# Routing and first transposes drawn forward in a fused attention and mixture-of-experts kernel: residual loads, one-hot table, first expert rows

**Trace summary.** The page is one execution under the profiler, slowest core; times in us unless marked ns, Lnnn a source line. Parts: engine busy times, 40 slices in busy tenths (PEclk is TensorE's granted clock), DMA queues, the critical chain, the costliest instruction groups (busy, mean ns, idle before and its releaser), DMA issues.

```text
span 859.6 us, 21563 instructions
## 1 busy us (share of the span) xinstructions
PE 707.2 (82%) x6874; PEld 553.4 (64%) x6875; DVE 467.4 (54%) x1600; ACT 408.8 (48%) x1128; POOL 417.6 (49%) x429
## 2 busy tenths in 40 slices
PE   1689887998685746765837999999999999999984
PEld 0456665666353523443525888888888888888763
DVE  5788786777787776667541333333333333443321
ACT  4668787777463443344403444444444444444331
POOL 5656676666453342233411455555555555544432
PEclk9989999899787887768657999999999999999998
DMA  7134333333212121111112344444444444443331
GB/s 251 37 101 149 111 100 99 100 115 102 74 39 69 43 53 53 50 38 37 51 29 50 68 75 76 74 75 74 74 78 78 76 76 80 76 75 58 54 56 19
DMA packets 87991, 64.26 MB, mean 75 GB/s; under 512 B 54675, under 2 KB 81556, under 8 KB 87924
## 3 DMA queue, kind: packets, MB, share of 16 engines
q1 hardware_dynamic: 73204, 43.69, 18.7%
q0 software_dynamic: 13632, 18.91, 14.2%
q10 hardware_dynamic: 1088, 0.79, 0.3%
HBM read 36.08 MB, written 17.96 MB: 63 GB/s over the span
## 4 chain that ended last, share of the span: by engine, by line
SPq 38%; issue 23%; POOL 19%; PE 9%; DMA 7%; DVE 3%; ACT 1%; POOLq 0%; DVEq 0%
SPq L687 37%; DMA xb<-x 6%; PE bank L283 5%; POOL stage L836 3%; POOL w1l L838 3%; PE bank L1197 3%; POOL w2l L838 3%; POOL xb L829 2%; POOL ke L816 1%; POOL cum L827 1%; POOL rows L743 1%; POOL atl L823 1%; SPq L655 1%; DMA w1h<-x 0%; DVE w1h L1237 0%
## 5 line engine op out<-in xcount | busy, mean ns | idle before, releaser
L283 PE MATMUL bank<-stage,w1h 128*128 128x256 f16 (+1 forms) x1248 | 198.8, 266 | 16.1 <-DMA stage<-xin 12.6
L283 PE MATMUL bank<-stage,w1l 128*128 128x256 f16 (+1 forms) x624 | 164.4, 266 | 0.0
L1197 PE MATMUL bank<-w2h,pt 128*128 x568 | 154.9, 273 | 5.9 <-issue 4.7
L1197 PE MATMUL bank<-w2l,pt 128*128 x568 | 154.8, 273 | 0.0
L1197 PE MATMUL bank<-w2h,spare 128*128 x568 | 154.8, 273 | 0.0
L283 PEld LDWEIGHTS bank<-stage,w1h 128*128 x1248 | 115.1, 99 | 36.4 <-issue 18.7
L1019 ACT ACTIVATE pt<-ss 128x512 f16<-128x512 f32 (+1 forms) x78 | 41.8, 583 | 168.7 <-PE bank L1197 164.1
L823 POOL TENSOR_TENSOR atl<-attn,ath 128x128 f16<-128x128 f32 x32 | 13.8, 432 | 179.4 <-ACT ath L955 179.4
L871 POOL DMA_INDIRECT out<-attn,rows_to x35 | 61.8, 1766 | 72.5 <-DMA out<-attn,rows_to 47.4
L871 POOL DMA_INDIRECT out<-res,rows_to x36 | 59.8, 1660 | 71.4 <-DMA stage<-rows 50.7
L1285 DVE CUSTOM_DVE_ANT_0 ss<-bank,causal 128x256 f32<-128x256 f32 x128 | 46.7, 421 | 52.6 <-PE bank L1059 52.6
(11 more groups left out here) (249 smaller groups left out, 1714.2 us busy)
## 6 DMA issues: line engine op xcount, KB each, us to landing
stage<-w1c SPq DMA_DIRECT2D x16, 512.0 KB, 3.7
stage<-w2c SPq DMA_DIRECT2D x16, 512.0 KB, 3.6
xb<-x SPq DMA_DIRECT2D x32, 128.0 KB, 3.5
out<-res SPq DMA_DIRECT2D x32, 128.0 KB, 2.8
stage<-xin SPq DMA_TRANSPOSE x144
stage<-rows SPq DMA_TRANSPOSE x140
w1h<-x SPq DMA_DIRECT2D x8, 256.0 KB, 4.5
xin<-x SPq DMA_DIRECT2D x16, 128.0 KB, 3.5
```

The costliest lines, as they stand in the source:

```text
L283: ins = pe.matmul(dst, lhs(a, k), rhs(c, k), start=(n == 0), stop=(n == len(terms) - 1))
L1197: ins = pe.matmul(bY[h][:, 0:D], (hh, hl)[a][:, f, h * P:(h + 1) * P], (w2h, w2l)[c][:, DS(which * (FC * D) + f * D, D)], start=(f == a == ...
```

**Old kernel.**

- median of three runs: 864.01 us (861.52 to 864.52)
- the profiled execution, its own time: 861.36 us
- its span: 859.6 us
- mean granted TensorE clock over it: 0.908
- PE, DVE, ACT, POOL busy: 82%, 54%, 48%, 49%
- steps 3 to 17 (weight halves for tile 3 to tile 17): 70.9 to 207.8 us
- steps 18 to 31: 216.2 to 420.8 us
- first of SyncE's transposes (L687): 442.85 us

**Computes.**

```python
xn = layernorm(x)                                   # x: [2, 2048, 256] f32
q, k, v = xn @ Wq, xn @ Wk, xn @ Wv                 # 16 heads of 16
# heads 0..3: softmax attention over windows of 128 that look back one window, causal
# heads 4..15: causal linear attention, running context in blocks of 64
attn = concat(local, linear) @ Wo + bo
scores = xn @ router_w.T                            # 8 experts, top 2, softmax of the two scores
for e in range(8):
    ffn += gelu(xn @ w1[e].T) @ w2[e].T * weight_e  # width 1024
out = x + attn + ffn
```

**Modification.** Four things move, and the arithmetic stays as it was. SyncE loads the residual rows of a tile one step earlier, in step tile+1 and not tile+2. The routing's stages are put in fewer steps: both picks in step 18, totals and blocks in step 19, weights, ranks and slots in step 20, and the one-hots in steps 21 to 28 (they were in 23 to 30). The table matmul of a batch and the addition of its result come two steps after its one-hots and not one, so in steps 23 to 30 (24 to 31 before). The gathers of the first rows are issued in step 30 (31 before). The first two groups of transposes are put into SyncE's steps 31 and 32; they stood behind all its steps.

```diff
-        (COPIED, SECOND, TOTALS, RANKS, SLOTS, HOT) = (SCORED, SCORED + 1, SCORED + 2, SCORED + 3, SCORED + 4, SCORED + 5)
-        TABLE = HOT + BATCHES
+        COPIED, TOTALS, RANKS, HOT = SCORED, SCORED + 1, SCORED + 2, SCORED + 3
+        TABLE = HOT + 1 + BATCHES
...
 # SyncE, step
-                    if t.has(-2):
-                        b = t.row(-2)
-                        t.wait(s["res_in"], -4)
-                        sp.dma_start(xb[b][:], x[DS(t.first_row(-2), P), :]).then_inc(xb_loaded[b], 16)
+                    if t.has(-1):
+                        b = t.row(-1)
+                        t.wait(s["res_in"], -3)
+                        sp.dma_start(xb[b][:], x[DS(t.first_row(-1), P), :]).then_inc(xb_loaded[b], 16)
...
+                    if t.t in (NT - 1, NT):
+                        turn_early(t.t - NT + 1)
...
                 def turn_rows(i, m):
                     if isinstance(i, int) and i == 0:
-                        turn_early(m)
                         return
...
 # GpSimd: route_reset in step COPIED (was SECOND); ScalarE: route_act in step TOTALS (was SECOND)
...
 # TensorE and VectorE, step
-                    if HOT < t.t <= HOT + BATCHES:
-                        route_table(pe, t.t - HOT - 1)
+                    if HOT + 1 < t.t <= TABLE:
+                        route_table(pe, t.t - HOT - 2)
...
-                        if HOT < t.t <= HOT + BATCHES:
-                            route_sum(dve, t.t - HOT - 1)
+                        if HOT + 1 < t.t <= TABLE:
+                            route_sum(dve, t.t - HOT - 2)
...
 # VectorE, end of step
                     if t.t == COPIED:
                         route_first(dve)
-                    if t.t == SECOND:
                         route_second(dve)
                     if t.t == TOTALS:
+                        route_blocks(dve)
+                    if t.t == RANKS:
                         route_weights(dve)
-                    if t.t == RANKS:
-                        route_blocks(dve)
-                    if t.t == SLOTS:
                         route_slots(dve)
...
-                    if t.t == TABLE + 1:
+                    if t.t == NT:
                         route_experts(dve)
```

More of the change, by code:

```diff
@@ L839, in step @@
                                            ALU.subtract).then_inc(s["stage_lo"], 1)
-                    if t.t == SECOND:
+                    if t.t == COPIED:
                         route_reset(pool)
@@ L991, in step @@
                                        scale=UN_XW).then_inc(s["v_in"], 1)
-                    if t.t == SECOND:
+                    if t.t == TOTALS:
                         route_act(act)
```

**After the run.** Run time went down by 6.4%.

| | before | changed |
|---|---|---|
| median | 862.92 us (861.52 to 864.52, 4 runs) | 807.37 us (806.94 to 808.07, 4 runs) |
| ratio of times | | 0.9356, 95% interval 0.9335 to 0.9378 |
| span of the profiled execution | 859.6 us | 806.3 us |
| granted TensorE clock, mean | 0.908 | 0.928 |

Both spans can be cut at the same places: GpSimd's low weight half (L838 before, L839 after) of steps 3, 18 and 31, the eight intervals that hold one-hots (steps 23 to 31 before, 21 to 29 after), and the first expert matmul. The times are the starts of these instructions in the traces, in us.

What follows compares the result with a forecast made beforehand. Attention was taken as a ring of waits between engines in program order, nothing saturated, with expert layers keeping their length. The sum was 864 - 10 - 30 - 10 + 4 = 818 us, range 798 to 842.

Steps and rivals of the forecast that it cites:

- The table wait: TensorE's 47.6 us idle before table matmuls in eight one-hot steps; 3.75 us a step returns, 30 us gained.
- The residual load: GpSimd's 14.7 us of waits in attention steps for residual rows; loading a step earlier gains 10 us.
- The first transposes: TensorE's 12.6 us wait at attention's end; issue in steps 31 and 32 gains 10 us, rest kept for last residual rows.
- Routing drawn together: Routing steps: each hides some 3 us of VectorE's extra work, so fewer steps hide less; 4 us lost.
- The strongest way to a slower kernel: SyncE's transposes hold back last residual loads and stores; attention ends 10 us later, piled-up routing outweighs table gain: 872 us.

**Why the prediction held, and where a step of it failed.**

The kernel takes 807.37 us and not 862.92, faster by 55.6 us. The main cause is that TensorE no longer stands at the head of each of eight steps before table matmuls whose one-hots VectorE is still writing: with the table put back to one step behind the one-hots, all else changed, the kernel took 834.35 us, so this alone is worth 27.0 us. The rest is the earlier residual load (12.6 us: with it undone 819.97 us), the first transposes within attention's last steps (11.7 us: undone 819.11 us) and the routing drawn together with its earlier gathers (6.1 us: undone 813.49 us). These sum to 57.4 us, close to the 55.6 measured. The prediction said 818 us, 10.6 us too long, by four terms. The last of them, a loss, was not found.

- **The table wait, 30 us forecast.** It argued that of the 47.6 us of idle only the work which TensorE could now do under the one-hots returns, as the one-hots still stand before the softmax reciprocals that TensorE needs next; 3.3 us a step at least, 3.75 taken. In the traces a one-hot step went from 17.05 to 13.62 us, 3.4 us, and the eight of them from 135.7 to 108.9. The mechanism held, and the least would have been the better number: 3.8 us of TensorE's work went under the one-hots, but they ended 0.3 us later in the step. The idle that did not return moved: TensorE's waits for the reciprocals grew from 18.5 to 50.1 us. Moving those reciprocals ahead of the one-hots confirmed it: 784.5 us, with the one-hot steps at 11.7 us.
- **The residual load, 10 us forecast.** Too low. It took the 14.7 us in which GpSimd waited for these rows and kept a third back because TensorE and VectorE were said to be close behind. Steps 3 to 18 fell from 145.3 to 130.9 us, 14.3, of which the load's place accounts for 10.8 when undone, and for 12.6 in the whole kernel. TensorE and VectorE were not as close behind as was said: a step takes 9.4 us with the load late and 8.7 with it early. The other 3.5 us go with something that the prediction did not have: the granted clock in these steps was 0.94 before and 1.00 after, but 0.99 with the load alone put back. Most of them, 2.6 us, lie around one load of the kernel before that took 6.25 us to land: TensorE waited 2.5 us behind it and worked through the next step at 0.55. With the load put back the same tile's took 5.20 us and the clock stayed up, so the load's place alone does not settle whether this happens.
- **The first transposes, 10 us forecast.** The wait was 12.6 us; 11.7 us were lost when their place alone was undone. The rest kept for late residual rows wasn't needed: also with the last two loads issued behind the transposes, attention's end took 22.5 us against 22.2.
- **Routing drawn together, 4 us of loss forecast.** This step of the prediction failed. It read two steps of 12.0 and 15.1 us as the price of one pick of an expert each, and held that each step hides some 3 us of VectorE's extra work. The traces don't bear this out: the picks themselves are 4.0 and 3.3 us of VectorE (216.21 to 220.21 and 230.43 to 233.69 us in the trace before), so the shorter one stood in the longer step. The longer step was the one at a granted clock of 0.66, where the step after it, with as much VectorE work (10.4 us against 9.8), took 11.6 us at 1.00. Both picks in one step took 14.9 us. Spread out again, the routing's steps took 68.95 us against 67.4, no less, and the kernel 6.1 us more. Of these, 3.5 us lie between step 31 and the first expert matmul, as the gathers come two steps later, a gain that the forecast had at nothing; 1.6 are those of the routing's steps, hardly more than the 1.1 us by which the untouched expert layers differ between the two runs. So no loss was found where 4 us were forecast.

Against the parts as they measured alone, the forecast was 2.6 us low on the residual load, 1.7 us low on the transposes and 10.1 us off on the routing with its gathers, and 3 us high on the table wait: 11.4 us in all, where 10.6 lie between 818 and 807.4. The rest is that the four parts sum to 1.8 us more than the whole, and that the forecast started from 864 us where the kernel before took 862.9.

The strongest way to a slower kernel, loads and stores of the last residual rows held back by the transposes, did happen in SyncE's order: the last of these stores were issued after 395.97 us, behind the second group. It cost nothing that the traces show, as the first expert matmul started at 399.7 us, 1.1 us behind attention's last projection.

**What to carry to other kernels.**

When a wait at one instruction is removed, follow the program order of both engines to the next thing that the late engine owes: against 47.6 us of idle only 27 us came back, because the same engine's one-hots still stood ahead of a reciprocal of 0.16 us, and putting that small instruction first, in all of attention's steps, gave 22.9 us more, until VectorE was busy for 11.6 of a one-hot step's 11.7 us. In a software pipeline give what one engine writes last in a step a full step before another reads it first, and put short results that others wait for ahead of long work that nobody waits for yet. Don't read the cost of work out of the length of the step that holds it; read it from its own instructions, with the granted clock beside it.

**What the runs showed of the hardware.**

TensorE's granted clock follows its idle time within a step. The changed kernel's one-hot step of 316.0 to 329.6 us, by stretch:

```profile
316.00:319.00 3.00, 3.00 (x46) 1.91 (x45) 2.93 (x7) 2.29 (x7) 2.80 (x2) 1.00 0.00 0
319.00:322.30 3.30, 0.04 (x5) 0.04 (x5) 3.21 (x18) 0.00 (x0) 0.00 (x0) 0.77 0.50 159
322.30:327.50 5.20, 5.20 (x34) 2.96 (x35) 3.33 (x17) 3.07 (x12) 0.64 (x2) 0.50 0.17 50
327.50:329.60 2.10, 2.10 (x25) 1.83 (x23) 1.53 (x6) 1.35 (x5) 2.04 (x3) 0.97 0.02 4
```

It is at the upper level (2.4 GHz) in the first stretch, idle for 3.3 us in the second, and then works for 5.2 us at the lower one (0.50, 1.2 GHz), before it is back up. In the kernel before, 5.4 us of idle from 369.5 us were followed by 11.6 us of work at 0.50 (the eight one-hot steps of that kernel had means from 0.60 to 0.90), and a wait of 2.5 us that ended at 148.28 us by a step at 0.55. So a wait can be paid twice, and with the reciprocals moved the clock of the one-hot stretch was 0.93.

In the one-hot steps some VectorE instructions that start beside GpSimd's long subtraction (L838 or L839, 2.13 us) last until that one is done. In the steps shown the first one-hot took 2.13 us before and the others 0.24; after the change it is the product L1391 that is caught, 1.63 us from 316.73, where GpSimd's ran from 316.01 to 318.14 and the same product took 0.36 us where it started with GpSimd idle (at 49.67 us). The reduction and the reciprocal ahead of it, each with one input, ran beside the same subtraction in 0.34 and 0.23 us. The Trainium skill's page "SBUF — State Buffer", section "Who interferes with whom", says that a VectorE instruction with two SBUF inputs, or in a two-port mode, and a GpSimd instruction that reads SBUF shut each other out until the first is done. The product has two such inputs, and the rows agree: both VectorE instructions ended within 0.3 us of GpSimd's. The first one-hot has one, and that it ran in a two-port mode no row shows.
